# Scatters of routed rows paced by the start of expert tiles, in a two-layer attention and mixture-of-experts kernel

### Which function is being tuned?

```
x = x + attn_a(layernorm(x))    # 8 heads of 16, causal, with a rank-one bias in the scores
x = x + ffn(layernorm(x))       # 8 experts, top 2 of them for each token
x = x + attn_b(layernorm(x))    # 16 heads of 8, not causal
x = x + ffn(layernorm(x))

def ffn(t):
    top_v, top_i = top_k(t @ Wr.T + br, 2);  w = softmax(top_v)
    o_e = relu(t @ W1[e].T + b1[e]) @ W2[e].T + b2[e]
    return layer_norm(t + sum over the two chosen e of w_e * o_e) * gamma + beta
```

### What was edited?

It concerns POOL's stream alone. Other streams keep their order.

- From step 22 on (`s >= TAIL`) POOL runs a new function `beside_tiles`. It does `pool_rstd` of the routing stage in layer 1, then `number`, then four times: wait for `h_ps` of a tile (that tile's first hidden product is done), one `send`, the result scatters of that tile. Four tiles go with each step: 12 in layer 0 (steps 22 to 24), 8 in layer 1 (steps 22, 23). The `pool_rstd` of layer 0's output stage stands after the third of the four.
- In step 21, where some stages are no longer running, the sends that waited for nothing get a wait (`late`): layer 0 the third for `lg_ps` and the fourth for `onT_ps`, layer 1 for two `exp_done` of the last stage, `tT_ps` and `lg_ps`. All of these but `exp_done` are increments of PE.
- The `more` calls between the sends go, since `beside_tiles` covers their steps.

```
+                def beside_tiles():
+
+                    if li and RTE in on_:
+                        pool_rstd(pool, TN, "t", V[RTE], sl[RTE])
+                    number()
+                    for i in range(2 * QC):
+                        if SND in on_:
+                            pool.wait_ge("h_ps", (NJ * li + tiles_done.j) * FC + 1)
+                            send(i // 2, i % 2)
+                            tiles_done()
+                        if i == 2 and not li and OUT in on_:
+                            pool_rstd(pool, TN, "t", V[OUT], sl[OUT])
+
+                if isinstance(s, int) and s >= TAIL:
+                    beside_tiles()
+                    return
...
-                    more(0, 2)
                     number()
-                    send(0, 0, EXPS, 0, 2)
-                    send(0, 1, EXPS, 1, 0)
-                    more(1, 1)
-                    send(1, 0, EXPS, 1, 2)
+                    send(0, 0, EXPS, 0, 2, ("exp_done", e0 + (b[LAST] * G + G - 1) * NB + 1))
+                    send(0, 1, EXPS, 1, 0, ("exp_done", e0 + (b[LAST] * G + G) * NB))
+                    send(1, 0, EXPS, 1, 2, ("tT_ps", V[RTE]))
...
-                    send(1, 1, EXPS, 2, 2)
+                    send(1, 1, EXPS, 2, 2, ("lg_ps", V[RTE]))
...
-                    more(1, 1, 1)
-                    send(1, 0, EXPS, 0, 1)
-                    send(1, 1, EXPS, 0, 2)
-                    more(2, 0, 0)
+                    send(1, 0, EXPS, 0, 1, ("lg_ps", V[RTE]))
+                    send(1, 1, EXPS, 0, 2, ("onT_ps", V[OUT]))
```

More of the change, by code:

```diff
@@ L1309, in number, with send @@
                     pool.wait_ge("id_done", V[SND], apart=True)
-                def send(c, k, st, g, bank):
+                def send(c, k, st=None, g=0, bank=0, late=None):
                     if SND not in on_:
@@ L1315, in send @@
                     slot = sl[SND]
-                    paced(st, g, bank)
+                    if st is not None:
+                        paced(st, g, bank)
+                    if late and st not in on_:
+                        pool.wait_ge(*late)
                     nc.gpsimd.indirect_dma_start(
@@ L1339, in step @@
                         shift_and_add(pool, nc.gpsimd, b[0], slot)
-                    send(1, 1, EXPS, 2, 2)
+                    send(1, 1, EXPS, 2, 2, ("lg_ps", V[RTE]))
                 else:
-                    more(0, 1, 2)
                     number()
```

### What does the profiler show before the change?

The page is one execution under the profiler, slowest core; times in us unless marked ns, Lnnn a source line. Parts: engine busy times, 40 slices in busy tenths (PEclk is TensorE's granted clock), DMA queues, the critical chain, the costliest instruction groups (busy, mean ns, idle before and its releaser), DMA issues.

```text
span 949.7 us, 20537 instructions
## 1 busy us (share of the span) xinstructions
PE 773.2 (81%) x6134; PEld 550.4 (58%) x6160; DVE 612.9 (65%) x2239; ACT 469.6 (49%) x1116; POOL 438.8 (46%) x567
## 2 busy tenths in 40 slices
PE   3689999987788899934899999999988778999920
PEld 1456566654676788832455555555544567988820
DVE  3456666665446565644888898898886445666657
ACT  3366666654322233313477777777767323333324
POOL 3003454445354457441343675675323544665643
PEclk9999999998788999975799999999999878999965
DMA  7645555542554778724434535534421547787864
GB/s 205 138 85 121 136 132 130 131 94 70 153 162 143 225 233 242 229 88 109 136 97 127 146 98 137 149 99 131 119 72 33 167 132 208 232 235 224 238 177 128
DMA packets 109422, 140.37 MB, mean 148 GB/s; under 512 B 14689, under 2 KB 88545, under 8 KB 106753
## 3 DMA queue, kind: packets, MB, share of 16 engines
q1 hardware_dynamic: 100688, 121.26, 47.4%
q0 software_dynamic: 8640, 17.97, 5.7%
HBM read 101.96 MB, written 35.75 MB: 145 GB/s over the span
## 4 chain that ended last, share of the span: by engine, by line
PE 55%; DVE 16%; issue 8%; ACT 6%; DMA 6%; another core or an unknown queue 3%; POOL 3%; SPq 2%; DVEq 0%; POOLq 0%; ACTq 0%
PE attn L1530 13%; PE attn L780 6%; PE max L746 6%; PE score L1521 6%; PE max L1521 5%; DVE mx L1029 5%; PE score L722 4%; PE misc L816 3%; PE misc L788 2%; PE misc L846 2%; DMA qst<-scr 2%; ACT prob L491 2%; PE attn L1510 2%; ACT parts L508 1%
## 5 line engine op out<-in xcount | busy, mean ns | idle before, releaser
L1029 DVE TENSOR_REDUCE mx<-max 128x2 f32<-128x512 f32 x352 | 237.0, 683 | 84.9 <-PE max L746 75.0
L491 ACT ACTIVATE prob<-score 128x512 f32<-128x512 f32 x352 | 206.6, 603 | 113.7 <-PE score L722 103.2
L1610 POOL DMA_INDIRECT ys<-yt,idw x142 | 137.3, 967 | 133.2 <-DVE yt L1584 104.0
L1317 POOL DMA_INDIRECT xs<-row,index x128 | 129.2, 1009 | 150.0 <-ACT prob L491 124.8
L1530 PE MATMUL attn<-wsl,prob 128*128 128x128 f32 x1136 | 155.1, 287 | 26.2 <-ACT prob L1547 10.9
L1530 PEld LDWEIGHTS attn<-wsl,prob 128*128 128x128 f32 x1136 | 141.1, 198 | 36.0 <-issue 22.7
L746 PE MATMUL max<-kst,qst 72*128 72x256 bf16 (+2 forms) x768 | 141.4, 274 | 20.6 <-DVE mx L1029 12.3
L722 PE MATMUL score<-qst,kst 74*128 74x256 bf16 (+2 forms) x768 | 135.5, 265 | 3.7 <-DMA qst<-mparts 2.4
L1547 ACT ACTIVATE prob<-score,wsl 128x256 f32<-128x256 f32 (+1 forms) x78 | 35.5, 455 | 191.3 <-PE score L1521 158.8
L780 PE MATMUL attn<-prob,vaug 128*32 128x256 f32 (+1 forms) x1536 | 116.5, 375 | 2.1 <-ACT prob L491 0.8
L746 PEld LDWEIGHTS max<-kst,qst 72*128 72x128 bf16 (+1 forms) x768 | 62.1, 101 | 80.9 <-issue 35.5
(11 more groups left out here) (163 smaller groups left out, 1180.6 us busy)
## 6 DMA issues: line engine op xcount, KB each, us to landing
wsl<-in_wall SPq DMA_DIRECT2D x78, 578.0 KB
scr<-parts SPq DMA_DIRECT2D x32, 384.0 KB, 3.0
qst<-scr SPq DMA_DIRECT2D x64, 192.0 KB
kst<-scr SPq DMA_DIRECT2D x16, 576.0 KB
xt<-xs SPq DMA_DIRECT2D x64, 132.0 KB
row<-row SPq DMA_DIRECT2D x32, 128.0 KB
yg<-ys SPq DMA_DIRECT2D x32, 128.0 KB, 2.8
kst<-scr SPq DMA_DIRECT2D x16, 192.0 KB
```

The lines of the kernel that those rows point to most:

```text
L491: nc.scalar.activation(prob[:, g % 2, k, :], pS[(g * NB + k) % 2][:, :], ACT.Exp)\
L1029: nc.vector.tensor_reduce(mx[:, sl[4], a:a + 2 * n - 1:2], pM[(g * NB + k) % 2][:, :].rearrange("p (h w) -> p h w", h=n), axis=AX.X, op=AL ...
L1317: nc.gpsimd.indirect_dma_start(out=xs, out_offset=bass.IndirectOffsetOnAxis(ap=index[:, slot, c, k:k + 1], axis=0), in_=row[:, slot, c, k, ...
L1610: nc.gpsimd.indirect_dma_start(out=ys, out_offset=bass.IndirectOffsetOnAxis(ap=idw[:, k, c, 0:1].bitcast(U32), axis=0), in_=yt[:, k, c, :] ...
```

### What were the times without the change?

| what | us |
|---|---|
| median of 3 executions | 956.28 |
| lowest and highest of them | 945.92, 957.8 |
| the profiled execution's own time | 951.57 |
| its span, first to last instruction | 949.7 |

### What happened to the run time?

| what | before | after |
|---|---|---|
| median, us (runs) | 945.92 (5) | 934.65 (5) |
| lowest, highest | 941.94, 957.8 | 931.7, 935.48 |
| profiled execution, us | 951.57 | 935.48 |
| its span | 949.7 | 933.6 |

A forecast was written before the change was run, and what follows sets the result against it. Mostly PE-bound (81% busy), with PE stalling when POOL's scatter rows hold up its increments. Terms -31.0 - 1.0 + 6.0 + 2.0 = -24.0 us from the 952.9 mean gave 929 us; 8-in-10 range 918 to 948.

The forecast's parts named there:

- the stalls are not POOL's doing: Rival: in the tail, loads at that time delay the increments, so stalls stay; 951.57 to 952.9 us, chance 0.12.
- the whole excess: Extra time of slow tiles beside the attention tails over quiet ones: 15.6 us in layer 0, 15.4 in layer 1.
- Part 1: Steps 22 and later: rows of six and eight scatters become rows of three, gaining 31.0 us; lower bound nothing.
- it never gets further ahead or behind than one tile: Steps 22 and later: POOL issues result, result, send, then idles until the next `yt`.
- Part 2: In 20 tail tiles a third scatter stands behind two, costing 0.3 us each, 6.0 us; bounds 0 and 28.
- The text's own mark: Sign for the paced tail tiles: the cost of the third scatter is wrongly judged if they take over 5.5 us.
- half the cure: Rival: dense rows of three partly join, tail tiles lose 1.0 us each; sum -10, 943 us, chance 0.18.
- Part 3: Step 21: later third and fourth sends in layer 0 gain 1.0 us, bounds 0 and 1.95; layer 1 nothing.
- Parts 4 and 5: POOL's scatter count and `h_ps` waits cost nothing; later sends cost nothing, at most 3.8 us if cover is gone.
- Part 6: Loads beside the shorter tails get less time for their bytes; 2.0 us given back, bounds 0 and 6.

The follow-up runs named there:

- p_pool1: Kernel before, with one extra result scatter to a spare table behind the two of six tiles per layer (rows of three); ratio 1.0069.
- p_pool4: Kernel before, with four extra result scatters to spare tables at six tiles per layer (rows of six); ratio 1.0712.
- p_sp4: Kernel before, with four transfers of 128 rows of 512 bytes to spare tables at six tiles per layer, issued by SP; ratio 1.0049.
- p_dense: Kernel before, with one extra result scatter at each of twelve tiles per layer, neighbours included (twenty-four rows of three); 981.89 us, ratio 1.0435.
- e_pads_act: Changed kernel with every second pad-row write issued by ACT instead of SP; 932.02 us, ratio 0.9898 to the kernel before.
- e_spread: Changed kernel with the tail's sends spread over fewer neighbouring tiles, as many scatters; 927.34 us, ratio 0.9864 to the kernel before.

### Why was the prediction right in part and wrong in part?

**Mechanism: right in who holds whom, but a term is missing.** The prediction read the earlier trace rows as POOL's scatters holding up PE's increments. p_pool1 to p_pool4 against p_sp4 show that, and the rival "the stalls are not POOL's doing" falls. The Trainium skill, page "TensorE: Matmul & The Clock Gate", section "The cost: per-tile semaphore tail", gives about 26 ns for an increment; the rows of p_pool4 show 5.3 us for one, so beside such a row the trace doesn't agree. The missing term is the clock. The prediction took the whole excess for time in which "PE stands still", and called the tiles just after a stall slow without asking why. They are slow by a granted clock of 0.50, and of the 13.1 us that tiles 1 to 11 and 1 to 7 won, 8.5 are clock and 4.6 are waits.

**Part 1, -31.0: right as a list of what could go, wrong in that rows would become rows of three everywhere.** The tiles of 10 and 11 us went. But "it never gets further ahead or behind than one tile" failed: rows of four, five and seven are in the tail of the changed kernel. I read it so that a late `yt` brings two tiles' results close together, and the next step's COPY and send need no wait then. The 31.0 was also the excess of the longest of seven executions; their mean sum is 5.0 us shorter.

**Part 2, +6.0: the step that failed.** I took 0.3 us a tile from one tile with three scatters. Measured are 5.51 - 4.68 = 0.83 us for eleven tiles of layer 0 and 5.24 - 4.17 = 1.07 us for seven of layer 1, together 16.6 us for 18 tiles, some 18 for the 20. p_pool1 says 0.62 for a lone row of three, p_dense 1.17 for dense ones, so even without joined rows it is two to four times what I took; how much of the 16.6 is joined rows and how much is SP's queue isn't told apart. The text's own mark, over 5.5 us a tile, was passed in layer 0. This is the rival "half the cure", with its joined rows and its 1.0 us a tile; it gave -10, and the runs -13 and -14.

**Part 3, -1.0: right.** 1.6 us in the profiles; the whole time doesn't show it.

**Parts 4 and 5, nothing: right as far as seen.** No chain shows a wait for a later send.

**Part 6, +2.0: perhaps judged by the wrong measure.** I asked whether the DMA engines could carry the bytes; they could, 166 and 179 GB/s are not full. By the chain what is short is SP's time to issue, 5.0 us for a tile with pads. Tiles 8 to 11 of layer 1 lost 2.9 us, to it or to the last rows; how much in layer 0 isn't told apart, since the two profiles of the same kernel differ by 3.7 us there. The Trainium skill, page "DMA: Bandwidth & Descriptors", section "Rules for kernel authors", says that spreading transfers over more issuing engines gives no bandwidth and only saves the time to issue; e_pads_act agrees, in that SP's steps left the chain while the GB/s were no limit.

**The sum.** Tile stretches: -31 + 6 + 2 = -23 was forecast, 131.7 - 140.2 = -8.5 and 130.8 - 140.2 = -9.4 measured against the profiled execution. Of the 14 missing, about 12 are part 2 (18 instead of 6), the rest part 6. Against the mean of the seven profiles, 135.2, it is only -3.5 and -4.4, and with step 21 some 5 to 6 us. The intervals of the whole times give 8.6 and 8.4 us at the least (945.92 x 0.0091, 939.53 x 0.0089), so single profiles don't hold the whole gain, and where the rest lies isn't shown. The span fell by 16.1 us, of which 4.4 lie ahead of step 21, outside the change: chance.

**What stays open.** Why PE's increments are held: no run looked at which path POOL's issuing and PE's and SP's semaphores share, and none issued plain transfers from POOL. Where the gain lies that the stretches don't show. Whether e_spread is worth anything over the change, for which the intervals are too wide.

### What carries over to other kernels?

Where a compute engine's consumers wait for something "remote", look at what POOL issues at that time, and price a row of indirect transfers by a probe, since one undisturbed tile gave less than half of the true cost. See in the probe's trace that the rows are as long as you meant. Split a stretch into PE's wait and PE's busy time, since a stall can lower the clock of what follows. Take the size of a loss from several executions, not from one. Breaking up long rows pays, as the cost grows faster than the row, but pacing spreads a smaller cost over all tiles, and a queue that is late once joins its rows again. When a stretch gets shorter, ask of the loads not only for the bytes but for the time that the issuing engine needs for each.

### What did the runs show of the hardware that was not expected?

- Semaphore increments of PE reach others late beside back-to-back indirect transfers of POOL: in layer 1 a row of three, four and six scatters costs 0.62, 1.65 and 4.60 us, and a dense row of three 1.17; a single increment was 5.3 us late beside six.
- After PE had stood still for 3.73 and 4.15 us (before, p_pool4) the granted clock fell to 0.50 (764 to 768 us) and 0.65 (876 to 879), and a product of 1.95 us took 3.67. In tiles 1 to 7 of layer 1 it was 0.81 with rows of six and eight and 1.00 with paced ones.
- The held increments come out one by one: in the kernel before, the instructions behind three of them start at 761.73, 763.15 and 764.56, 1.42 and 1.41 us apart. A pause of about 1 us between two rows doesn't end it: ACT's copy was 2.4 us late beside a row of three that stood 1.06 us behind another.
- SP is slowed as well: steps of its queue that last 0.02 to 0.40 us at 287.5 to 288.7 last 0.70 us beside POOL's next rows.
- The same bytes in four transfers issued by SP cost 0.30 us a place in layer 1.
